# A two-expert gated attention kernel: the gates' scratch from PSUM to SBUF, their operations moved by a step at the end

## The chip, the cores and the metric

One NeuronCore of a Trainium2 chip. The metric is the device time of one execution in microseconds. An execution is also profiled; its times are those of the views below. The engines are TensorE (PE), VectorE (DVE), ScalarE (ACT), GpSimd (POOL) and SyncE (SP, which only issues DMAs here). A semaphore is what one engine counts up and another waits on; each engine works through its own list strictly in order, so whatever waits holds all that stands behind it.

## What is computed

`x` is 4096 rows of 256. After a layer norm `xn`, the result is `x + s * g`:

```python
q, k, v = xn @ Wq.T + bq, xn @ Wk.T + bk, xn @ Wv.T + bv
qk = q @ k.T                                    # 4096 x 4096
theta = 0.5 + 0.2*sigmoid(qk) + 0.15*tanh(qk) + 0.1*relu(qk)
s = (softmax(theta) @ v) @ Wo.T + bo
top_gates, top_idx = top_k(softmax(xn @ gate_w.T + gate_b), 2)
y = sum of the 2 chosen experts' outputs (xn @ expert_w[e].T + expert_b[e]), each times its gate
g = silu(y)
```

## The kernel before, in words

The first 250 us (roughly) make the layer norm, the keys and values, the expert choice and the expert outputs, which lie in DRAM (`ys_dram`). The rest is the attention, with this change inside it.

**Chunks and steps.** The queries go in `NB` = 16 batches j of 256 rows, the keys in `CPB` = 8 chunks of 512, so there are `NS` = 128 chunks, numbered s = 8j + c. Every float32 product is made of three passes of high and low parts. All four engines run through the same loop over steps s = 7 to 139, each writing its own part of it; in step s they treat different chunks:

- TensorE: `score(s)` (L718, 24 matmuls into one half of `ps_s`), then `weigh(s - 12)` (L1011, 24 matmuls p times v into `ps_o`, for the last batch into `last_o`, which lies in `ps_s`).
- ScalarE: `tanh_half` of chunk s (L733), exp of chunk s - 10 in its ring buffer (L1096), `p_hi`, the rounded part of the exp (L1101), `tanh_full` (L737). `p_hi` and `p_lo` have two buffers, so p_hi of chunk e waits until weigh e - 2 is done (`pv_done`).
- VectorE: running maximum (L745, L742 in a batch's first chunk), `add_relu` (L748), `theta` (L753). With a batch's last chunk it folds the maximum (L1180); a step later TensorE transposes that (`maxima`, L1039), VectorE reduces it to `row_max` (L1167), TensorE spreads it (L1063), and ScalarE copies it to `top_z` (`shift_rows`, L1077).
- GpSimd: subtracts `top_z` from chunk s - 9 (L1209) and makes `p_lo` of chunk s - 10 (L1215). For the last batch, where VectorE has no scores left, VectorE does both: the shift (`shift_last`, L1150) from chunk 120 on and `low_last` (L1157) from chunk 118 on.

**The tail.** The last score is chunk 127. Steps 128 to 139 hold only exps, p_hi, shifts, p_lo and weighs 116 to 127, and gates.

**The gates.** Tile i = 2j + q (q = 0, 1) is one of the 32 tiles of 128 rows. Its gate needs two rows of expert outputs, which GpSimd gathers into `yg[:, q, 0]` and `yg[:, q, 1]` (L1201, in the chunks 4 to 7 of the batch's steps; the two of a tile in following steps). Then there are four operations on 128x256: ScalarE's first product (`weigh_first`, L1072), into `ps_w[:, 0]`; VectorE's `mix` (L1115), second product plus the first; ScalarE's tanh (`gate_tanh`, L1081), into `ps_w[:, 1]`; and VectorE's `gate` (L1120). The weights hold a factor that makes (tanh(z) + 1) * z the silu. `ps_w` is a single buffer in PSUM, so the product of tile i waits for the gate of tile i - 1 (`g_done`, L1071). `outputs(j)` (L1122) then multiplies the weighed values by both and adds x; the last batch's is `last_outputs` (L1135).

The steps of these: the first product in step `scale_step(j, q)` = 8j + 15 + q, behind the step's exp and p_hi. Mix, tanh and gate all stand one step later: mix first in VectorE's step, tanh ahead of the exp in ScalarE's, gate last in VectorE's but for the outputs. For batch 14 that is the products in steps 127 and 128 and the rest in 128 and 129; for batch 15, 135 and 136, and 136 and 137.

Below, exp 118 means the exp of chunk 118, and likewise for the others.

Of the kernel before, what the change touches and what calls it, by code (L numbers as in the profile page):

```python
# [9 lines left out]
ALU = mybir.AluOpType  # L10
ACT = mybir.ActivationFunctionType
AX = mybir.AxisListType

P = 128
S = 4096
D = 256
# [3 lines left out]
GT = 2  # L20
# [24 lines left out]
NB = S // GW  # L45
KPC = 4
CPB = NT // KPC
NS = NB * CPB
# [10 lines left out]
def after(engine, semaphore, count):  # L59
    if count > 0:  # L60
        engine.wait_ge(semaphore, count)
# [27 lines left out]
def build(nc, x, wq, wk, wv, wo_t, small, gate_0, expert_rows, expert_0, bo, out):  # L89
# [6 lines left out]
    with ctx:  # L96
# [3 lines left out]
        def ps(name, shape, where):  # L100
            return where.enter_context(nc.psum_tensor(name, shape, F32))
# [13 lines left out]
        weight = sb("weight", [P, NT, 2])  # L115
# [131 lines left out]
        with nc.Block() as block:  # L247
# [696 lines left out]
            with ExitStack() as ph:  # L944
                yg = sb("yg", [P, GT, 2, D], F32, ph)
# [7 lines left out]
                rinv = sb("rinv", [P, 2, 1], F32, ph)  # L953
                ring += [sb(f"ring{n}", [P, KPC, GW], F32, ph) for n in range(EARLY, RING)]
                ps_m = ps("ps_m", [P, 2, GW], ph)
                ps_w = ps("ps_w", [P, 2, D], ph)
                ps_o = ps("ps_o", [P, 2, BANK], ph)

                x_loaded, out_stored = [sem("x_loaded0"), sem("x_loaded1")], [sem("out_stored0"), sem("out_stored1")]
# [4 lines left out]
                y1_done, mix_done, tanh_done, g_done = map(sem, ("y1_done", "mix_done", "tanh_done", "g_done"))  # L964
# [9 lines left out]

                def scale_step(j, q):
                    return CPB * j + PV_LAG + 3 + q

                @block.sync
                def _(sp):
# [30 lines left out]
                def _(pe):  # L1010
# [32 lines left out]
                    for s in range(EARLY, NS + PV_LAG):  # L1043
                        j, c = s // CPB, s % CPB
                        if s < NS:
                            if c == 0:
                                if j == 1:
                                    pe.wait_ge(y_out, NU)
                                    busy(ps_o[:, 0, 0:P], 16)
                                pe.wait_ge(xq_loaded[j % 2], 32 * (j // 2 + 1))  # L1050
                            pe.wait_ge(b_done, s - 1)
                            score(s)
                        if c == 0 and j < NB:
                            maxima(j)
                        if s >= PV_LAG:
                            weigh(s - PV_LAG)
                        if s == NS:
                            maxima(j)
                        if c == 0 and j <= NB:
                            pe.wait_ge(max_done, j)  # L1060
                            after(pe, top_done, j - 1)
                            for q in range(GT):
                                mm = nc.tensor.transpose(ps_m[:, 1, q * P:(q + 1) * P], row_max[:, q].broadcast_to([P, P]), ident[:])  # L1063
                            mm.then_inc(top_ready, 1)

                @block.scalar
                def _(act):
                    def weigh_first(j, q):
                        i = GT * j + q
                        act.wait_ge(yg_loaded[q], 32 * (j + 1))  # L1070
                        after(act, g_done, i)  # L1071
                        nc.scalar.activation(ps_w[:, 0], yg[:, q, 0], ACT.Identity, scale=weight[:, i, 0:1]).then_inc(y1_done, 1)  # L1072

                    def shift_rows(j):
                        act.wait_ge(top_ready, j)
                        after(act, d_done, CPB * (j - 2))
                        nc.scalar.copy(top_z[:, (j - 1) % 2, 0, :], ps_m[:, 1, :]).then_inc(top_done, 1)  # L1077

                    def gate_tanh(i):
                        act.wait_ge(mix_done, i + 1)  # L1080
                        nc.scalar.activation(ps_w[:, 1], yg[:, i % GT, 1], ACT.Tanh).then_inc(tanh_done, 1)  # L1081

                    for s in range(EARLY, NS + PV_LAG):
                        j, c, e = s // CPB, s % CPB, s - EXP_LAG
                        if s < NS:
                            tanh_half(act, s)
                        for q in range(GT):
                            if (s - scale_step(0, q) - 1) % CPB == 0 and s > scale_step(0, q):
                                gate_tanh(GT * ((s - scale_step(0, q) - 1) // CPB) + q)
                        if 0 <= e < NS:  # L1090
                            if e < LAST:
                                act.wait_ge(d_done, e + 1)
                            else:
                                act.wait_ge(d_last, e - LAST + 1)
                            er = ring[e % RING]
                            nc.scalar.activation(er[:], er[:], ACT.Exp, scale=0.1).then_inc(exp_done, 1)  # L1096
                            if s == NS:
                                shift_rows(j)
                            act.wait_ge(exp_done, e + 1)
                            after(act, pv_done, e - PBUF + 1)  # L1100
                            nc.scalar.copy(p_hi[:, e % PBUF], er[:]).then_inc(p_hi_done, 1)  # L1101
                        if s < NS:
                            tanh_full(act, s)
                        if c == 0 and j < NB:
                            shift_rows(j)
                        for q in range(GT):
                            if (s - scale_step(0, q)) % CPB == 0 and s >= scale_step(0, q):
                                weigh_first((s - scale_step(0, q)) // CPB, q)

                @block.vector  # L1110
                def _(dve):
                    def mix(i):
                        dve.wait_ge(y1_done, i + 1)
                        g = yg[:, i % GT, 1]
                        nc.vector.scalar_tensor_tensor(g, g, weight[:, i, 1:2], ps_w[:, 0], ALU.mult, ALU.add).then_inc(mix_done, 1)  # L1115

                    def gate(i):
                        dve.wait_ge(tanh_done, i + 1)
                        g = yg[:, i % GT, 1]
                        nc.vector.scalar_tensor_tensor(g, ps_w[:, 1], 1.0, g, ALU.add, ALU.mult).then_inc(g_done, 1)  # L1120

                    def outputs(j):  # L1122
                        dve.wait_ge(pv_done, CPB * (j + 1))
# [35 lines left out]

                    for s in range(EARLY, NS + PV_LAG):  # L1160
                        j, c = s // CPB, s % CPB
                        for q in range(GT):
                            if (s - scale_step(0, q) - 1) % CPB == 0 and s > scale_step(0, q):
                                mix(GT * ((s - scale_step(0, q) - 1) // CPB) + q)
                        if c == 0 and j <= NB:
                            dve.wait_ge(zt_ready, j)
                            nc.vector.tensor_reduce(row_max[:], ps_m[:, 0].rearrange("p (q n) -> p q n", q=GT), AX.X, ALU.max  # L1167
# [5 lines left out]
                        if s < NS:  # L1173
# [3 lines left out]
                            if c == CPB - 1:  # L1177
# [1 line left out]
                                after(dve, zt_ready, j)  # L1179
                                nc.vector.tensor_reduce(zfold[:], zmax[:].rearrange("p k q -> p q k"), AX.X, ALU.max  # L1180
                                                        ).then_inc(folded, 1)
                        for q in range(GT):
                            if (s - scale_step(0, q) - 1) % CPB == 0 and s > scale_step(0, q):
                                gate(GT * ((s - scale_step(0, q) - 1) // CPB) + q)
                        if s >= PV_LAG and (s - PV_LAG) % CPB == CPB - 1:
                            if s - PV_LAG < NS - 1:
                                outputs((s - PV_LAG) // CPB)
# [73 lines left out]
```

## Time and profile before

| | |
|---|---|
| device time, three runs | 970.92, 974.2, 980.51 us (median 974.2) |
| device time of the profiled execution | 972.68 us |
| its span, first to last instruction | 970.5 us |
| mean granted TensorE clock (of full speed) | 0.991 |
| busy: PE, DVE, ACT, POOL | 923.4, 670.5, 627.8, 714.3 us |

The view by window gives how long each engine was busy in a stretch; the timeline lists instructions with start and duration, and in brackets how long the engine had stood idle before one and what released it. A "landing" is a DMA's last byte, counted from its issue.

### The profile page before, as it was taken

The page shows a single profiled execution, that of the slowest core. Times are in us where ns is not written, and L with a number is a line of the kernel's source. Part 1 is how long each engine was busy: PE and PEld are TensorE (multiplying, and loading weights), DVE is VectorE, ACT ScalarE, POOL GpSimd, SP SyncE. Part 2 cuts the span into 40 slices and gives each one's busy share as a digit, 9 for nine tenths or more (in the row PEclk, how much of TensorE's full clock was granted, in tenths as well). Part 3 has the DMA queues.
Part 4 walks back from the last instruction along what each step waited for, and adds up shares of the span by engine and source line. Part 5 has one row for each costly group of instructions (what it writes and reads, how often), then busy time and mean ns, then how long its engine had stood idle before and what let it go on. Part 6 is the DMA issues. An engine that isn't in the chain of part 4 may idle for free.

```text
span 970.5 us, 18978 instructions
## 1 busy us (share of the span) xinstructions
PE 923.4 (95%) x7556; PEld 910.6 (94%) x7556; DVE 670.5 (69%) x866; ACT 627.8 (65%) x777; POOL 714.3 (74%) x430
## 2 busy tenths in 40 slices
PE   5898979998899999999999999999999999999977
PEld 5888878988899999999999999999999999999977
DVE  7668664425777777777777777776767776767775
ACT  2664335544776767777767767677767676777654
POOL 2776720001899989989898989898989898999831
PEclk9899999999999999999999999999999999999999
DMA  9876447673011110101010101010101011110101
GB/s 309 274 249 205 153 138 246 213 235 109 11 34 34 33 52 16 61 6 61 13 54 23 50 22 45 23 45 28 39 28 39 31 36 34 34 34 12 39 17 44
DMA packets 53864, 75.94 MB, mean 78 GB/s; under 512 B 6034, under 2 KB 35219, under 8 KB 53395
## 3 DMA queue, kind: packets, MB, share of 16 engines
q1 hardware_dynamic: 41728, 47.72, 16.0%
q0 software_dynamic: 6144, 16.79, 5.5%
q10 hardware_dynamic: 5906, 10.24, 2.8%
q8 instruction: 60, 0.98, 0.4%
q14 instruction: 26, 0.20, 0.1%
HBM read 39.60 MB, written 35.13 MB: 77 GB/s over the span
## 4 chain that ended last, share of the span: by engine, by line
PE 78%; DVE 6%; ACT 6%; DMA 6%; issue 3%; POOL 1%; ACTq 0%; SPq 0%; DVEq 0%
PE ps_s L726 36%; PE ps_o L1028 12%; PE ps_o L1029 11%; PE ps_o L1030 11%; DMA expert_out_scratch<-y_sb 4%; PE ps_y L794 1%; PE ps_v L455 1%; ACT y_sb L828 1%; DMA x_all<-in_x 1%; ACT x_all L204 1%; DVE ring L748 1%; PE ps_v L442 1%; DVE p_lo L1157 1%; PE ps_x L195 1%; ACT th L733 1%
## 5 line engine op out<-in xcount | busy, mean ns | idle before, releaser
L1209 POOL TENSOR_TENSOR ring<-ring,top_z 128x1024 f32<-128x1024 f32 x120 | 289.6, 2414 | 110.0 <-ACT top_z L1077 109.0
L1215 POOL TENSOR_TENSOR p_lo<-ring,p_hi 128x1024 fp32r<-128x1024 f32 x118 | 285.0, 2415 | 53.2 <-ACT p_hi L1101 53.2
L726 PE MATMUL ps_s<-xq_hi,k_hi 128*128 128x256 f32 x1008 | 287.3, 285 | 10.6 <-DVE ring L753 8.8
L726 PE MATMUL ps_s<-xq_lo,k_hi 128*128 128x256 f32 x1008 | 285.6, 283 | 0.0
L726 PE MATMUL ps_s<-xq_hi,k_lo 128*128 128x256 f32 x1008 | 285.5, 283 | 0.0
L1028 PE MATMUL ps_o<-vals,p_hi 128*128 128x258 f32 x960 | 273.6, 285 | 3.0 <-DVE p_lo L1157 3.0
L1029 PE MATMUL ps_o<-vals,p_hi 128*128 128x256 f32 x960 | 271.5, 283 | 0.0
L1030 PE MATMUL ps_o<-vals,p_lo 128*128 128x258 f32 x960 | 271.1, 282 | 0.0
L753 DVE SCALAR_TENSOR_TENSOR ring<-ps_s,ring 128x1024 f32<-128x1024 f32 x126 | 153.8, 1221 | 124.5 <-ACT ps_s L737 124.5
L726 PEld LDWEIGHTS ps_s<-xq_hi,k_hi 128*128 128x128 f32 x1008 | 193.1, 192 | 12.0 <-DVE ring L753 9.8
L1101 ACT CAST p_hi<-ring 128x1024 fp32r<-128x1024 f32 x128 | 134.5, 1051 | 107.0 <-PE ps_o L1030 104.0
L726 PEld LDWEIGHTS ps_s<-xq_hi,k_lo 128*128 128x128 f32 x1008 | 193.6, 192 | 0.0
L726 PEld LDWEIGHTS ps_s<-xq_lo,k_hi 128*128 128x128 f32 x1008 | 193.3, 192 | 0.0
L733 ACT ACTIVATE th<-ps_s 128x1024 f32<-128x1024 f32 x126 | 129.6, 1028 | 98.2 <-PE ps_s L726 96.7
L1028 PEld LDWEIGHTS ps_o<-vals,p_hi 128*128 128x128 f32 x960 | 182.3, 190 | 3.4 <-DVE p_lo L1157 3.4
L745 DVE SCALAR_TENSOR_TENSOR zmax<-ps_s,zmax 128x1024 f32<-128x1024 f32 x110 | 134.7, 1224 | 69.7 <-ACT th L733 69.6
L1030 PEld LDWEIGHTS ps_o<-vals,p_lo 128*128 128x128 f32 x960 | 182.7, 190 | 0.0
L1029 PEld LDWEIGHTS ps_o<-vals,p_hi 128*128 128x128 f32 x960 | 182.5, 190 | 0.0
L748 DVE SCALAR_TENSOR_TENSOR ring<-ps_s,th 128x1024 f32<-128x1024 f32 x126 | 152.9, 1214 | 0.0
L1096 ACT ACTIVATE ring<-ring 128x1024 f32<-128x1024 f32 x128 | 134.5, 1051 | 2.1 <-DVE ring L1150 2.0
L737 ACT ACTIVATE ps_s<-ps_s 128x1024 f32<-128x1024 f32 x126 | 126.8, 1006 | 8.5 <-DVE ring L748 8.4
L429 POOL DMA_INDIRECT expert_rows_scratch<-x_all,slot x64 | 66.1, 1033 | 27.3 <-issue 24.7
(212 smaller groups left out, 1163.1 us busy)
## 6 DMA issues: line engine op xcount, KB each, us to landing
xr<-expert_rows_scratch SPq DMA_DIRECT2D x39, 256.0 KB, 3.4
expert_out_scratch<-y_sb ACTq DMA_DIRECT2D x39, 256.0 KB, 3.3
xn_t_scratch<-k_hi SPq DMA_DIRECT2D x16, 256.0 KB, 2.9
xn_t_scratch<-k_lo SPq DMA_DIRECT2D x16, 256.0 KB, 3.7
xq_hi<-xn_t_scratch SPq DMA_DIRECT2D x16, 256.0 KB, 2.6
xq_lo<-xn_t_scratch SPq DMA_DIRECT2D x16, 256.0 KB, 2.9
x_in<-in_x SPq DMA_DIRECT2D x32, 128.0 KB, 2.0
out_y<-x_in SPq DMA_DIRECT2D x32, 128.0 KB, 1.9
```

Source lines behind the costliest of these rows:

```text
L726: mm = nc.tensor.matmul(chunk_ps(s)[:, kt, :], left, right, start=n == 0, stop=n == 3 * KD - 1)
L733: nc.scalar.activation(th[:], chunk_ps(s), ACT.Tanh, scale=0.5).then_inc(th_done, 1)
L745: nc.vector.scalar_tensor_tensor(zmax[:], chunk_ps(s), 0.0, zmax[:], ALU.max, ALU.max).then_inc(c_done, 1)
L748: nc.vector.scalar_tensor_tensor(ring[s % RING][:], chunk_ps(s), 0.0, th[:], ALU.max, ALU.add).then_inc(a_done, 1)
L753: nc.vector.scalar_tensor_tensor(er[:], chunk_ps(s), 1.5, er[:], ALU.mult, ALU.add).then_inc(b_done, 1)
L1028: nc.tensor.matmul(o[:, 0:VW], hi, v[:, 0:VW], start=begin, stop=False, skip_group_check=True)
L1029: nc.tensor.matmul(o[:, 0:D], hi, v[:, VW:VW + D], start=False, stop=False, skip_group_check=True)
L1030: mm = nc.tensor.matmul(o[:, 0:VW], lo, v[:, 0:VW], start=False, stop=end, skip_group_check=True)
L1096: nc.scalar.activation(er[:], er[:], ACT.Exp, scale=0.1).then_inc(exp_done, 1)
L1101: nc.scalar.copy(p_hi[:, e % PBUF], er[:]).then_inc(p_hi_done, 1)
L1209: nc.gpsimd.tensor_tensor(ring[d % RING][:], ring[d % RING][:], top_z[:, d // CPB % 2].broadcast_to([P, KPC, GW]), ALU.subtract).then_inc( ...
L1215: nc.gpsimd.tensor_tensor(p_lo[:, e % PBUF], ring[e % RING][:], p_hi[:, e % PBUF].bitcast(F32), ALU.subtract).then_inc(p_lo_done, 1)
```

## The change

`ps_w` is gone. The first product is written over its own input `yg[:, q, 0]`, the tanh over it in turn, so both inputs of mix and gate now lie in SBUF, and the product's wait on `g_done` falls away. In steps below 128 all stands where it stood. From step 128 on: mix is one step behind the product, as before, but last in VectorE's step; tanh is two steps behind the product and last in ScalarE's step; gate is three steps behind the product. The last maximum (j = 16) is spread by TensorE in step 129, behind weigh 117, instead of in 128, and ScalarE copies it behind exp 119 instead of exp 118.

```diff
-                ps_w = ps("ps_w", [P, 2, D], ph)
+                def tanh_step(j, q):
+                    return scale_step(j, q) + (1 if scale_step(j, q) + 1 < NS else 2)
+
+                def gate_step(j, q):
+                    return scale_step(j, q) + (1 if scale_step(j, q) + 1 < NS else 3)
+
+                def tiles_at(step, s):
+                    return [(j, q) for j in range(NB) for q in range(GT) if step(j, q) == s]
+
+                def mix_step(j, q):
+                    return scale_step(j, q) + 1
...
-                        if c == 0 and j <= NB:
+                        if c == 0 and j < NB or s == NS + 1:
                             pe.wait_ge(max_done, j)
...
-                        after(act, g_done, i)
-                        nc.scalar.activation(ps_w[:, 0], yg[:, q, 0], ACT.Identity, scale=weight[:, i, 0:1]).then_inc(y1_done, 1)
+                        nc.scalar.activation(yg[:, q, 0], yg[:, q, 0], ACT.Identity, scale=weight[:, i, 0:1]).then_inc(y1_done, 1)
...
-                        nc.scalar.activation(ps_w[:, 1], yg[:, i % GT, 1], ACT.Tanh).then_inc(tanh_done, 1)
+                        nc.scalar.activation(yg[:, i % GT, 0], yg[:, i % GT, 1], ACT.Tanh).then_inc(tanh_done, 1)
...
-                        for q in range(GT):
-                            if (s - scale_step(0, q) - 1) % CPB == 0 and s > scale_step(0, q):
-                                gate_tanh(GT * ((s - scale_step(0, q) - 1) // CPB) + q)
+                        if s < NS:
+                            for j2, q in tiles_at(tanh_step, s):
+                                gate_tanh(GT * j2 + q)
...
-                            if s == NS:
+                            if s == NS + 1:
                                 shift_rows(j)
...
-                        for q in range(GT):
-                            if (s - scale_step(0, q)) % CPB == 0 and s >= scale_step(0, q):
-                                weigh_first((s - scale_step(0, q)) // CPB, q)
+                        if s >= NS:
+                            for j2, q in tiles_at(tanh_step, s):
+                                gate_tanh(GT * j2 + q)
+                        for j2, q in tiles_at(scale_step, s):
+                            weigh_first(j2, q)
...
-                        nc.vector.scalar_tensor_tensor(g, g, weight[:, i, 1:2], ps_w[:, 0], ALU.mult, ALU.add).then_inc(mix_done, 1)
+                        nc.vector.scalar_tensor_tensor(g, g, weight[:, i, 1:2], yg[:, i % GT, 0], ALU.mult, ALU.add).then_inc(mix_done, 1)
...
-                        nc.vector.scalar_tensor_tensor(g, ps_w[:, 1], 1.0, g, ALU.add, ALU.mult).then_inc(g_done, 1)
+                        nc.vector.scalar_tensor_tensor(g, yg[:, i % GT, 0], 1.0, g, ALU.add, ALU.mult).then_inc(g_done, 1)
...
+                        if s < NS:
+                            for j2, q in tiles_at(mix_step, s):
+                                mix(GT * j2 + q)
...
+                        if s >= NS:
+                            for j2, q in tiles_at(mix_step, s):
+                                mix(GT * j2 + q)
+                        for j2, q in tiles_at(gate_step, s):
+                            gate(GT * j2 + q)
```

ScalarE's list in steps 128 to 130, before. `ring10` holds chunk 118, `ring11` 119, `ring0` 120; L1072 is the first product of tile 29, L1081 the tanhs of tiles 28 and 29, in brackets what is waited for:

```order
L1081 ACTIVATE ps_w<-yg 128x256 [waits mix_done]
L1096 ACTIVATE ring10<-ring10 128x1024 [waits d_done]
L1077 COPY top_z<-ps_m 128x256 [waits d_done,top_ready]
L1101 CAST p_hi<-ring10 128x1024 [waits pv_done,exp_done]
L1072 ACTIVATE ps_w<-yg,weight 128x256 [waits g_done,yg_loaded1]
L1081 ACTIVATE ps_w<-yg 128x256 [waits mix_done]
L1096 ACTIVATE ring11<-ring11 128x1024 [waits d_done]
L1101 CAST p_hi<-ring11 128x1024 [waits pv_done,exp_done]
```

The same place with the change (L1107 exp, L1112 p_hi, L1083 product, L1088 top_z, L1092 tanh):

```order
L1107 ACTIVATE ring10<-ring10 128x1024 [waits d_done]
L1112 CAST p_hi<-ring10 128x1024 [waits pv_done,exp_done]
L1083 ACTIVATE yg<-yg,weight 128x256 [waits yg_loaded1]
L1107 ACTIVATE ring11<-ring11 128x1024 [waits d_done]
L1088 COPY top_z<-ps_m 128x256 [waits d_done,top_ready]
L1112 CAST p_hi<-ring11 128x1024 [waits pv_done,exp_done]
L1092 ACTIVATE yg<-yg 128x256 [waits mix_done]
L1107 ACTIVATE ring0<-ring0 128x1024 [waits d_last]
L1112 CAST p_hi<-ring0 128x1024 [waits pv_done,exp_done]
```

The tanhs have moved behind p_hi 119 and p_hi 120, and the copy to top_z behind exp 119. VectorE's list from p_lo 126 on (`ring6`), before; L1115 is the mix and L1120 the gate, of tiles 30 and 31:

```order
L1115 SCALAR_TENSOR_TENSOR yg<-yg,weight,ps_w 128x256 [waits y1_done]
L1150 TENSOR_TENSOR ring7<-ring7,top_z 128x1024 [waits b_done,top_done]
L1157 TENSOR_TENSOR p_lo<-ring6,p_hi 128x1024 [waits pv_done,p_hi_done]
L1120 SCALAR_TENSOR_TENSOR yg<-ps_w,yg 128x256 [waits tanh_done]
L1115 SCALAR_TENSOR_TENSOR yg<-yg,weight,ps_w 128x256 [waits y1_done]
L1157 TENSOR_TENSOR p_lo<-ring7,p_hi 128x1024 [waits pv_done,p_hi_done]
L1120 SCALAR_TENSOR_TENSOR yg<-ps_w,yg 128x256 [waits tanh_done]
```

With the change (L1163 shift, L1170 p_lo, L1128 mix, L1133 gate):

```order
L1163 TENSOR_TENSOR ring7<-ring7,top_z 128x1024 [waits b_done,top_done]
L1170 TENSOR_TENSOR p_lo<-ring6,p_hi 128x1024 [waits pv_done,p_hi_done]
L1128 SCALAR_TENSOR_TENSOR yg<-yg,weight 128x256 [waits y1_done]
L1170 TENSOR_TENSOR p_lo<-ring7,p_hi 128x1024 [waits pv_done,p_hi_done]
L1128 SCALAR_TENSOR_TENSOR yg<-yg,weight 128x256 [waits y1_done]
L1133 SCALAR_TENSOR_TENSOR yg<-yg 128x256 [waits tanh_done] x2
```

Both gates now stand behind the last p_lo, and no mix ahead of p_lo 126.

## Rows read from the trace of the kernel before

**Rows 1.** Busy us and count of each engine, clock, DMA, by window: 250 to 900.
```profile
250.00:900.00 650.00, 650.00 (x5438) 650.00 (x5437) 471.87 (x491) 466.78 (x519) 590.62 (x282) 1.00 0.11 34
```

**Rows 2.** Timeline of PE in the tail: start, duration, form, idle before, releaser.
```profile
925.58 0.43 PE L1063 MATMUL ps_m<-ident,row_max 128*128 128x128 f32 x2 [1.34 <-DVE row_max L1167]
...
929.93 0.39 PE L1028 MATMUL ps_o<-vals,p_hi 128*128 128x258 f32 x1 [1.05 <-DVE p_lo L1157]
...
935.09 0.39 PE L1028 MATMUL ps_o<-vals,p_hi 128*128 128x258 f32 x1 [1.99 <-DVE p_lo L1157]
...
946.17 0.39 PE L1028 MATMUL ps_s<-vals,p_hi 128*128 128x258 f32 x1 [0.68 <-DVE p_lo L1157]
...
958.77 0.39 PE L1028 MATMUL ps_s<-vals,p_hi 128*128 128x258 f32 x1 [0.86 <-DVE p_lo L1157]
...
963.93 0.39 PE L1028 MATMUL ps_s<-vals,p_hi 128*128 128x258 f32 x1 [2.00 <-DVE p_lo L1157]
...
966.79 0.28 PE L1030 MATMUL ps_s<-vals,p_lo 128*128 128x258 f32 x1
```

**Rows 3.** Timeline of ACT in the tail.
```profile
925.22 0.39 ACT L1081 ACTIVATE ps_w<-yg 128x256 f32<-128x256 f32 x1 [1.64 <-DVE yg L1115]
925.55 1.04 ACT L1096 ACTIVATE ring<-ring 128x1024 f32<-128x1024 f32 x1
926.49 0.35 ACT L1077 COPY top_z<-ps_m 128x256 f32<-128x256 f32 x1
...
930.31 0.48 ACT L1072 ACTIVATE ps_w<-yg,weight 128x256 f32<-128x256 f32 x1 [2.51 <-DVE yg L1120]
...
939.83 1.05 ACT L1101 CAST p_hi<-ring 128x1024 fp32r<-128x1024 f32 x1 [2.24 <-PE ps_o L1030]
```

**Rows 4.** Timeline of DVE in the tail: p_lo 118, shift 120, p_lo 119.
```profile
927.83 2.05 DVE L1157 TENSOR_TENSOR p_lo<-ring,p_hi 128x1024 fp32r<-128x1024 f32 x1 [2.30 <-ACT p_hi L1101]
...
931.22 1.22 DVE L1150 TENSOR_TENSOR ring<-ring,top_z 128x1024 f32<-128x1024 f32 x1
933.81 1.23 DVE L1157 TENSOR_TENSOR p_lo<-ring,p_hi 128x1024 fp32r<-128x1024 f32 x1 [1.38 <-ACT p_hi L1101]
```

**Rows 5.** Groups of DVE's instructions by form, the mix: busy us, mean ns.
```profile
L1115 DVE SCALAR_TENSOR_TENSOR yg<-yg,weight,ps_w 128x256 f32<-128x256 f32 x32 | 15.1, 471 | 1.2 <-ACT ps_w L1072 1.2
```

**Rows 6.** Timeline of POOL in the tail.
```profile
925.40 0.97 POOL L1201 DMA_INDIRECT yg<-expert_out_scratch,y_row  x1 [0.16 <-issue]
926.38 2.40 POOL L1209 TENSOR_TENSOR ring<-ring,top_z 128x1024 f32<-128x1024 f32 x1
...
945.00 1.94 POOL L1201 DMA_INDIRECT yg<-expert_out_scratch,y_row  x1 [0.30 <-issue]
```

**Rows 7.** Timeline of DVE, POOL and PE at a batch boundary (the one near 507 us).
```profile
507.09 0.47 DVE L1115 SCALAR_TENSOR_TENSOR yg<-yg,weight,ps_w 128x256 f32<-128x256 f32 x1
507.47 0.42 DVE L1167 TENSOR_REDUCE row_max<-ps_m 128x2 f32<-128x256 f32 x1
...
511.59 1.23 DVE L753 SCALAR_TENSOR_TENSOR ring<-ps_s,ring 128x1024 f32<-128x1024 f32 x1 [1.10 <-ACT ps_s L737]
...
505.27 2.42 POOL L1215 TENSOR_TENSOR p_lo<-ring,p_hi 128x1024 fp32r<-128x1024 f32 x1
507.85 0.96 POOL L1201 DMA_INDIRECT yg<-expert_out_scratch,y_row  x1 [0.16 <-issue]
508.82 2.43 POOL L1209 TENSOR_TENSOR ring<-ring,top_z 128x1024 f32<-128x1024 f32 x1
...
509.35 0.38 PE L1063 MATMUL ps_m<-ident,row_max 128*128 128x128 f32 x2
```

**Rows 8.** The gathers (L1201): landing of the one at 925.40, then of all from 900 us.
```profile
DMA to landing us min/median/max: 3.6/3.6/3.6
...
DMA to landing us min/median/max: 2.7/2.8/5.5
```

**Rows 9.** The view by window, as rows 1, from 935 to 937.
```profile
935.00:937.00 2.00, 1.91 (x10) 1.91 (x11) 2.00 (x4) 1.28 (x2) 0.00 (x0) 0.60 0.00 0
```

More of the change, by code:

```diff
@@ L1161, in _ @@
                         j, c = s // CPB, s % CPB
-                        for q in range(GT):
-                            if (s - scale_step(0, q) - 1) % CPB == 0 and s > scale_step(0, q):
-                                mix(GT * ((s - scale_step(0, q) - 1) // CPB) + q)
+                        if s < NS:
+                            for j2, q in tiles_at(mix_step, s):
+                                mix(GT * j2 + q)
                         if c == 0 and j <= NB:
@@ L1181, in _ @@
                                                         ).then_inc(folded, 1)
-                        for q in range(GT):
-                            if (s - scale_step(0, q) - 1) % CPB == 0 and s > scale_step(0, q):
-                                gate(GT * ((s - scale_step(0, q) - 1) // CPB) + q)
+                        if s >= NS:
[3 more added lines that the diff above has]
+                            gate(GT * j2 + q)
                         if s >= PV_LAG and (s - PV_LAG) % CPB == CPB - 1:
```

## The prediction

> **What bounds the kernel now.** I read the busy time by window first. From 250 to 900 us TensorE is busy in all of 650.00 us, at full clock [rows 1]. There a step of the attention loop is 24 score and 24 weigh matmuls, and whatever VectorE, ScalarE or GpSimd save beside it is worth nothing, as long as none of them gets later than its slack. Only two things can move the time: a new TensorE wait in that stretch, or the tail behind the last score, from about 918 us.
>
> The timeline of TensorE in the tail shows where it restarts after a wait [rows 2]. It stands still 1.34 us ahead of the last maximum's spreading, then 1.05, 1.99, 0.68, 0.86 and 2.00 us ahead of a weigh, together 7.9 us, the five last ones on VectorE's low part of p (L1157). A weigh runs 24 matmuls: the four between 946.17 and 957.91 (958.77 less the 0.86) take 2.93 us each. So the tail is a chain ScalarE exp, ScalarE p_hi, VectorE p_lo, TensorE, and everything queued ahead of those operations on the two engines counts.
>
> What is queued there is the gate work. On ScalarE, tanh of tile 28 waits 1.64 us for the mix and stands ahead of exp 118, and the first product of tile 29 waits 2.51 us for VectorE's gate of tile 28, because both use the one ps_w; behind it stand tanh 29 and exp 119 [rows 3]. On VectorE the shift of chunk 120 starts at 931.22 though top_z was written by 926.84, since the mix of tile 29 is queued ahead of it [rows 3, 4]. The same pattern returns at tiles 30 and 31 and gives the 0.86 and 2.00.
>
> **The change, part by part.**
>
> *Scratch in SBUF.* 32 first products, 32 mixes, 32 tanhs and 32 gates stay. The wait of the product on the gate before it goes. In the tail that is the 2.51 us. In the middle it is worth nothing, TensorE being full.
>
> *Price of the scratch.* A mix took 471 ns with one input in PSUM (x32, [rows 5]). With both in SBUF the nearest row without GpSimd beside it is the shift, 1.22 us for 1024 columns [rows 4], which is a little over a nanosecond a column, so 0.3 to 0.5 us; I take 0.45, no change. With GpSimd beside it the one row of this trace is the p_lo at 927.83: 2.05 us instead of the 1.23 of its twin at 933.81, while GpSimd's subtraction ran from 926.38 to 928.78 [rows 4, 6]. It ended 1.1 us behind that one's end, as if it had waited for it. The Trainium skill says so outright ("SBUF — State Buffer", "SBUF: two separate sides"): a VectorE operation with two SBUF inputs and a GpSimd one that reads SBUF share a port pair by an exclusive lock, and the later one blocks until the first is through. It speaks against this change, as mix and gate had one PSUM input before and now have two in SBUF; the row bears it out once.
>
> So I price the lock for every mix and gate in the middle. At a batch boundary [rows 7] mix 0 starts at 507.09 while GpSimd's p_lo runs from 505.27 to 507.69. It would start at 507.69, 0.6 late, and push row_max (507.47 to 507.89) to about 508.5. TensorE spreads row_max at 509.35, so 0.8 us of slack remain of 1.4. The first gate, behind the 1.22-us operations, would meet GpSimd's 508.82 to 511.25 and end near 511.7, beside a theta that waits for ScalarE until 511.59; TensorE wants that theta two score blocks later. By the other end (no lock) it costs nothing. Either way TensorE does not wait: 0 for the 14 batches. GpSimd in turn is held up to 4 x 0.45 = 1.8 us a batch; it is idle for 650 - 590.62 us over the 14 batches [rows 1], 4.2 us each, so this is hidden too, and I take 0.
>
> *Head of the tail.* ScalarE is free at 925.22 - 1.64 = 923.58, so exp 118 starts there instead of at 925.55, and p_hi 118, with top_z's copy gone from between, near 924.7. VectorE takes p_lo 118 at 925.75 and ends it near 927.0 instead of 929.88. Weigh 117 no longer stands behind the spreading; it waits only for GpSimd's last p_lo, which ended just ahead of the gather at 925.40 [rows 6], so it starts near 925.3, not 925.8. Then comes the spreading (0.2 us) and weigh 118 without a wait, to about 931.7 instead of 933.1.
>
> *The new late part.* Moving the spreading puts top_z behind exp 119. And the product of tile 29, ahead of exp 119 on ScalarE, now meets its own gather: issued at 925.40 and landed 3.6 us later, at 929.0 [rows 6, 8]; before, the wait on the gate hid that. Exp 119 also needs GpSimd's shift of chunk 119, which ended at 928.78 and slips behind VectorE's p_lo 118 by up to half a microsecond. Then, from the landing L: product 0.33, exp 0.94 to top_z (925.55 to 926.49, [rows 3]), copy 0.38, shift 120 of VectorE 1.15, p_lo 119 1.22: weigh 119 at L + 4.1. L = 929.0 gives 933.1. GpSimd issued one gather while VectorE ran two-input operations: 1.94 us instead of 0.97, and the longest landing of the tail is 5.5 us [rows 6, 8]. That would be L = 930.9 and weigh 119 at 935.0. I take 933.7, nearer to the first, as this gather starts 0.3 us before p_lo 118 does: against 935.09 a gain of 1.4, bounds 2.0 and 0.1.
>
> *The outputs of batch 14.* The gate of tile 29 now stands between p_lo 121 and the outputs, which stand ahead of p_lo 122, for which TensorE waited 0.68 [rows 2]: a loss of 0.4 us, the length of a gate.
>
> *The end.* No gate work is left ahead of exp 126, p_lo 126, exp 127 or p_lo 127 that waits for another engine. The 0.86 and the 2.00 go. p_hi (1.05, [rows 3]) and p_lo (1.22) with their starts take about 2.4 us from the end of the weigh two before, under the 2.93 of a weigh, so TensorE sets the pace: from 957.91 two more weighs end at 963.8 instead of 967.1 [rows 2]. Gain 3.3. The last gates move behind p_lo 127 and have the last weigh to hide under. The gathers of batch 15 wait for the outputs of batch 14, as before, and come with them; the products of tiles 30 and 31 stand where they stood, some us behind their landings.
>
> *Sum.* 1.4 - 0.4 + 3.3 = 4.3 us. From the profiled execution's 972.68 us (span 970.5) that is 968.4; from the median of the three runs, 974.2, it would be 969.9. I name 969.0.
>
> *The clock.* It was granted at 0.60 from 935 to 937 us, after TensorE had stood still for 1.99 us [rows 9], so partly at 1.2 GHz; weigh 119 took from 935.09 until p_hi 121, which waits for its end, started at 939.83 [rows 3]: 4.7 us, about 1.5 more than the 3.17 of weigh 118 (929.93 to 933.10). The new stop ahead of weigh 119 is about 2.0 us, the same size, so I let the drop stay.
>
> **Rivals.**
>
> *The clock stays up.* The stops ahead of it are fewer (2.0 us, not 1.34, 1.05 and 1.99), and the 2.00 near the end stretched no weigh: the last one ran from 963.93 to 967.07 [rows 2]. Then 1.5 more come off: 972.68 - 5.8 = 966.9.
>
> *The gather holds the tail.* The 5.5-us landing comes true, weigh 119 starts at 935.0 and the gain there is 0.1: 972.68 - 3.0 = 969.7. For it: GpSimd's 1.94-us issue. Against: the median of the eight gathers from 900 us on is 2.8 us [rows 8].
>
> *The mixes lose their turn in the middle (slower).* If mix 0, held at 507.09, is not let in at 507.69 but behind GpSimd's next subtraction at 511.25, row_max is 4.2 us late, 2.8 more than its slack, and TensorE stands 2.8 us in each of 14 batches: +39 - 4 = about 1008. It decides from 1.4 us of lateness on; half of that price would already be near 988. Between the two lies a mild form, some half a microsecond a batch: +7 - 4.3 = 975.4. Against both: GpSimd's gather, not a subtraction, stands next there, and VectorE's blocked p_lo got its turn at once when GpSimd ended. The Trainium skill (same page, "Who interferes with whom") has the second one to issue block only until the first finishes; by that the slack holds, and no row here shows it for a mix.
>
> *Nothing changes,* because ps_w's wait returns as another: covered by the gather case, whose lower end is 972.
>
> **How the numbers follow.** Forecast (969.0) 0.50, clock stays up 0.20, gather 0.17, mild lock 0.08, strong lock 0.05. The likeliest one's own range is 966 to 971. The whole range, 963.0 to 977.0, adds the clock, the mild lock and the spread of the runs themselves (970.92 to 980.51 before). About 1% (9.7 us) is what a measurement can tell from no change. All the waits of the tail are 7.9 us, so faster by over 1% needs the full gain and luck: 0.07. Slower by over 1% is the strong lock: 0.06. Within 1%: 0.87.
>
> **What would show it.** Right: TensorE busy throughout 250 to 900; no wait ahead of the spreading or weigh 118; one near 2 us ahead of weigh 119, released by p_lo 119, with ScalarE's product of tile 29 released by the gather; the stop ahead of weigh 122 grown to about 1.1; none behind it. Lock right: VectorE's mixes at the boundaries longer than 471 ns wherever GpSimd subtracts. Wrong: a TensorE wait on row_max or theta before 900, or one left ahead of weigh 126 or 127.

## The result, and the profile after

The changed kernel takes 1012.95 us (median of four runs, 1009.64 to 1014.66) against 973.73 before: a ratio of 1.0393, 95% interval 1.0347 to 1.044. It is slower by about 39 us, where 969.0 us was forecast and 977.0 was the upper end of the range. The profiled execution took 1014.66 us, its span is 1012.8.

I look first at the middle, where nothing was to change. The view by window of the kernel after, with the columns of [rows 1]:

```profile
250.00:900.00 650.00, 621.57 (x5096) 618.75 (x5095) 516.80 (x462) 443.05 (x489) 555.69 (x264) 0.98 0.11 32
```

TensorE stands still for 28.4 of 650 us and issues 342 matmuls fewer than before. The view of waits, TensorE's from 245 us on (us in total, times, longest):

```profile
PE ps_s L726 <- DVE ring L753: 30.4, 15, 2.7
PE ps_o L1040 <- DVE p_lo L1170: 2.6, 1, 2.6
PE ps_o L1040 <- POOL p_lo L1230: 1.1, 1, 1.1
PE ps_s L1040 <- DVE p_lo L1170: 1.0, 1, 1.0
```

Fifteen times a score waits for a theta; the first of these (2.65 us at 252.90) lies ahead of the first gate, and the kernel before waits there too (1.51 at 243.76, 1.43 at 248.32). The other fourteen are 27.8 us. The last three lines are the whole tail. VectorE's groups by form show what makes theta late; L1133 is the gate, L1128 the mix:

```profile
L1133 DVE SCALAR_TENSOR_TENSOR yg<-yg 128x256 f32<-128x256 f32 x32 | 87.8, 2743 | 0.1
...
L1128 DVE SCALAR_TENSOR_TENSOR yg<-yg,weight 128x256 f32<-128x256 f32 x32 | 23.1, 720 | 0.0
```

A mix went from 471 ns [rows 5] to 720. The gate went from 0.4 us to 2.7 in the mean, and that mean hides two kinds. One batch boundary of the kernel after, VectorE, then GpSimd, then TensorE, from the timeline:

```profile
527.39 0.86 DVE L1128 SCALAR_TENSOR_TENSOR yg<-yg,weight 128x256 f32<-128x256 f32 x1
528.17 0.41 DVE L1180 TENSOR_REDUCE row_max<-ps_m 128x2 f32<-128x256 f32 x1
...
530.77 5.74 DVE L1133 SCALAR_TENSOR_TENSOR yg<-yg 128x256 f32<-128x256 f32 x1
536.43 1.21 DVE L753 SCALAR_TENSOR_TENSOR ring<-ps_s,ring 128x1024 f32<-128x1024 f32 x1
537.56 0.47 DVE L1128 SCALAR_TENSOR_TENSOR yg<-yg,weight 128x256 f32<-128x256 f32 x1
...
540.22 0.41 DVE L1133 SCALAR_TENSOR_TENSOR yg<-yg 128x256 f32<-128x256 f32 x1
...
528.12 0.97 POOL L1216 DMA_INDIRECT yg<-expert_out_scratch,y_row  x1 [0.16 <-issue]
529.11 2.40 POOL L1224 TENSOR_TENSOR ring<-ring,top_z 128x1024 f32<-128x1024 f32 x1
531.46 2.41 POOL L1230 TENSOR_TENSOR p_lo<-ring,p_hi 128x1024 fp32r<-128x1024 f32 x1
533.85 2.37 POOL L1224 TENSOR_TENSOR ring<-ring,top_z 128x1024 f32<-128x1024 f32 x1
540.59 2.43 POOL L1230 TENSOR_TENSOR p_lo<-ring,p_hi 128x1024 fp32r<-128x1024 f32 x1 [4.38 <-ACT p_hi L1112]
...
537.69 0.39 PE L726 MATMUL ps_s<-xq_hi,k_hi 128*128 128x256 f32 x1 [1.95 <-DVE ring L753]
```

The first gate of the batch lasts 5.74 us. It begins inside one GpSimd subtraction and ends 0.29 us after the end of the third (533.85 + 2.37 = 536.22); the three follow each other without a gap. The mix at 527.39 also begins inside a subtraction, but what follows that one is a gather, and it is through in 0.86 us. The second mix and gate (0.47, 0.41) meet an idle GpSimd. Theta (L753) stands behind the long gate, and TensorE waits 1.95 us. All 14 batches of the middle have this gate, 5.73 to 5.76 us.

The rest is the clock. In the view by window of the kernel after:

```profile
550.00:600.00 50.00, 48.02 (x402) 47.81 (x401) 40.51 (x41) 34.92 (x39) 42.85 (x22) 1.00 0.11 33
600.00:650.00 50.00, 48.03 (x390) 47.83 (x389) 39.18 (x36) 33.39 (x38) 41.91 (x21) 0.97 0.11 33
```

Both windows hold one wait of about 2 us and 48.0 us of busy time, but the second has 12 matmuls fewer at a granted clock of 0.97: part of it went at 1.2 GHz. The first mixes of the batches stand at 527.39, 576.01, 624.63 and 674.75, so a batch takes 48.6 us, or 50.1 with such a piece, against 46.4 before. From the first (281.18) to the last (920.91) it is 49.2 in the mean: 2.8 more, and 14 times that is 39 us. In this execution the last score ended at 964.61 instead of 918.24. The 7 us beyond the 39 are mostly there already at the first mix (281.18 instead of 275.10); the traces of the experiments below, with the same instructions up to there, have it anywhere from 271.7 to 280.1.

The tail, from the end of the last score to the end of the last weigh, went from 48.8 us (918.24 to 967.07) to 44.8. TensorE's restarts there, from the timeline of the kernel after, answer to [rows 2]:

```profile
971.68 0.39 PE L1040 MATMUL ps_o<-vals,p_hi 128*128 128x258 f32 x1 [1.07 <-POOL p_lo L1230]
...
980.49 0.48 PE L1040 MATMUL ps_o<-vals,p_hi 128*128 128x258 f32 x1 [2.56 <-DVE p_lo L1170]
...
991.86 0.39 PE L1040 MATMUL ps_s<-vals,p_hi 128*128 128x258 f32 x1 [0.97 <-DVE p_lo L1170]
```

Three stops instead of six, none in the last 17 us of the tail. What the one at 980.49 consists of stands in the timeline of ScalarE, VectorE and GpSimd (L1083 the product of tile 29, L1128 the mix of 28, L1216 the gather of 29):

```profile
970.96 1.05 ACT L1112 CAST p_hi<-ring 128x1024 fp32r<-128x1024 f32 x1
976.33 0.51 ACT L1083 ACTIVATE yg<-yg,weight 128x256 f32<-128x256 f32 x1 [4.32 <-DMA yg<-expert_out_scratch,y_row]
976.74 1.04 ACT L1107 ACTIVATE ring<-ring 128x1024 f32<-128x1024 f32 x1
...
972.04 1.23 DVE L1170 TENSOR_TENSOR p_lo<-ring,p_hi 128x1024 fp32r<-128x1024 f32 x1 [0.53 <-ACT p_hi L1112]
973.18 2.61 DVE L1128 SCALAR_TENSOR_TENSOR yg<-yg,weight 128x256 f32<-128x256 f32 x1
...
971.78 0.97 POOL L1216 DMA_INDIRECT yg<-expert_out_scratch,y_row  x1 [0.16 <-issue]
972.77 2.74 POOL L1224 TENSOR_TENSOR ring<-ring,top_z 128x1024 f32<-128x1024 f32 x1
```

ScalarE stands 4.32 us for the gather, which landed 4.5 us after its issue, not the 3.6 of [rows 8].

### The profile page after: what moved, and what is told of

It reads as the page before. It is cut to its first block, busy times and chain, and to the rows that moved or that the text cites. A ratio compares the mean times of both kernels' runs of the same rounds, so it can differ in the third digit from the quotient of the medians.

```text
span 1012.8 us, 18947 instructions
## 1 busy us (share of the span) xinstructions
PE 943.2 (93%) x7556; PEld 928.2 (92%) x7556; DVE 749.4 (74%) x866; ACT 631.6 (62%) x777; POOL 713.3 (70%) x430
## 4 chain that ended last, share of the span: by engine, by line
POOL 44%; issue 24%; PE 14%; DMA 7%; DVE 6%; ACT 4%; POOLq 0%; SPq 0%; ACTq 0%; DVEq 0%
POOL p_lo L1230 25%; POOL ring L1224 14%; POOL yg L1216 5%; DMA expert_out_scratch<-y_sb 5%; PE ps_s L726 4%; PE ps_v L455 1%; ACT y_sb L828 1%; PE ps_y L794 1%; PE ps_v L442 1%; DMA x_all<-in_x 1%; DVE ring L748 1%; ACT x_all L204 1%; PE ps_r L468 1%; PE ps_o L1040 1%; PE ps_x L195 1%
## 5 line engine op out<-in xcount | busy, mean ns | idle before, releaser
L726 PE MATMUL ps_s<-xq_hi,k_hi 128*128 128x256 f32 x1008 | 293.6, 291 | 39.3 <-DVE ring L753 36.2
L726 PE MATMUL ps_s<-xq_hi,k_lo 128*128 128x256 f32 x1008 | 290.9, 289 | 0.0
L726 PE MATMUL ps_s<-xq_lo,k_hi 128*128 128x256 f32 x1008 | 290.6, 288 | 0.0
L726 PEld LDWEIGHTS ps_s<-xq_hi,k_hi 128*128 128x128 f32 x1008 | 197.8, 196 | 43.5 <-DVE ring L753 40.1
L753 DVE SCALAR_TENSOR_TENSOR ring<-ps_s,ring 128x1024 f32<-128x1024 f32 x126 | 153.8, 1221 | 101.8 <-ACT ps_s L737 101.8
L726 PEld LDWEIGHTS ps_s<-xq_hi,k_lo 128*128 128x128 f32 x1008 | 198.7, 197 | 0.0
L726 PEld LDWEIGHTS ps_s<-xq_lo,k_hi 128*128 128x128 f32 x1008 | 198.4, 197 | 0.0
L1112 ACT CAST p_hi<-ring 128x1024 fp32r<-128x1024 f32 x128 | 134.5, 1050 | 90.6 <-PE ps_o L1042 86.2
L1107 ACT ACTIVATE ring<-ring 128x1024 f32<-128x1024 f32 x128 | 134.3, 1049 | 1.9 <-DVE ring L1163 1.8
L1133 DVE SCALAR_TENSOR_TENSOR yg<-yg 128x256 f32<-128x256 f32 x32 | 87.8, 2743 | 0.1
```

The lines of the kernel that those rows point to most:

```text
L726: mm = nc.tensor.matmul(chunk_ps(s)[:, kt, :], left, right, start=n == 0, stop=n == 3 * KD - 1)
L753: nc.vector.scalar_tensor_tensor(er[:], chunk_ps(s), 1.5, er[:], ALU.mult, ALU.add).then_inc(b_done, 1)
```

## The experiments

My theory after this: a VectorE operation with two inputs in SBUF, held by a GpSimd subtraction, is not let in between two that follow each other without a gap, but at GpSimd's first stop. Rivals: the new order of the tail costs the time; every operation with two SBUF inputs pays a price of its own; or the hold has a fixed length.

**Which part of the change.** The scratch alone, each operation in its old step:

```diff
-                        after(act, g_done, i)
-                        nc.scalar.activation(ps_w[:, 0], yg[:, q, 0], ACT.Identity, ...
+                        nc.scalar.activation(yg[:, q, 0], yg[:, q, 0], ACT.Identity, ...
-                        nc.scalar.activation(ps_w[:, 1], yg[:, i % GT, 1], ACT.Tanh) ...
+                        nc.scalar.activation(yg[:, i % GT, 0], yg[:, i % GT, 1], ACT.Tanh) ...
```

> The scratch goes to SBUF, every operation stays in the step it had before. Theory (a VectorE operation with two SBUF inputs gets in only when GpSimd stops between two operations): the first gate of each batch lasts 5.7 us as with the whole change, TensorE waits about 2 us a batch for theta, and without the new order of the tail, which won about 4 us, the time is 1013 + 4 = 1017 us. Rival (the new order, the steps of tanh, gate and spreading, slowed the kernel): 974 us.

1013.63 us, ratio 1.0427 (1.0379 to 1.0476), first gates 5.7 us in all 14 batches. The order of the tail is not the cause; the rival falls. The tail of this run is 45.9 us, not the 48.8 of the kernel before: most of what the whole change wins there (44.8) comes with the scratch alone. No stop is longer than 1.72 us, and the matmuls of weigh 119 keep their pace.

**Which operation.** One half of the scratch back in PSUM at a time (`ps_w` is declared again, and what reads the half reads it there):

```diff
-                        nc.scalar.activation(yg[:, i % GT, 0], yg[:, i % GT, 1], ACT.Tanh) ...
+                        after(act, g_done, i)
+                        nc.scalar.activation(ps_w[:, i % GT], yg[:, i % GT, 1], ACT.Tanh) ...
```

> The change with one thing undone: the tanh goes to PSUM again, one place for each of the two tiles, so the gate has one SBUF input and the mix still two (tanh waits for the gate before it, since both places share a bank). Theory: all gates 0.41 us, the first mixes 0.9 us because GpSimd issues a gather after the operation that they wait for, TensorE full in the middle, the tail 3 to 4 us shorter than before: 969 to 971 us. Rival (every operation with two SBUF inputs pays, mixes as gates): 990 us or more.

969.66 us, 0.9953 (0.9924 to 0.9983). The gates are 0.41 us again. The expectation missed two things: the tail, which is 43.5 us and so 5.4 shorter than before, with weigh 119 at its full pace, and the second mixes. VectorE and GpSimd at a boundary of this run:

```profile
518.07 3.48 DVE L1130 SCALAR_TENSOR_TENSOR yg<-yg,weight 128x256 f32<-128x256 f32 x1
521.48 1.21 DVE L745 SCALAR_TENSOR_TENSOR zmax<-ps_s,zmax 128x1024 f32<-128x1024 f32 x1
...
516.49 2.42 POOL L1232 TENSOR_TENSOR p_lo<-ring,p_hi 128x1024 fp32r<-128x1024 f32 x1
518.88 2.39 POOL L1226 TENSOR_TENSOR ring<-ring,top_z 128x1024 f32<-128x1024 f32 x1
524.12 2.44 POOL L1232 TENSOR_TENSOR p_lo<-ring,p_hi 128x1024 fp32r<-128x1024 f32 x1 [2.85 <-ACT p_hi L1114]
```

With the gate no longer held, the second mix comes earlier, meets two subtractions in a row and lasts until 0.28 us behind the second. So a mix is held just as a gate is. But this one costs nothing: behind the first gate no score of the middle waits.

```diff
-                        nc.scalar.activation(yg[:, q, 0], yg[:, q, 0], ACT.Identity, ...
+                        after(act, mix_done, i)
+                        nc.scalar.activation(ps_w[:, q], yg[:, q, 0], ACT.Identity, ...
```

> The other half undone: the first product goes to PSUM, the tanh stays in SBUF, so the mix has one SBUF input and the gate two. Theory: mixes 0.47 us, the first gates 5.7 us as with the whole change, 1012 to 1014 us. Rival (mix and gate share the price): near 990 us.

1008.55 us, 1.0377 (1.0328 to 1.0426). Mixes 0.47 us, first gates 6.1 to 6.2: they begin 0.4 us sooner in the same GpSimd operation and end at the same place in its list. The time is below the 1012 to 1014 expected, but the interval overlaps with that of the whole change. So the gate's second SBUF input alone makes the loss.

**What ends the hold.** GpSimd is made to stop, in the step of the first gate, at one place or one operation later:

```diff
                         if 0 <= e < LOW_LAST:
+                            for j2, q in tiles_at(gate_step, s):
+                                if q == 0 and s < NS:
+                                    pool.wait_ge(g_done, GT * j2 + 1)
```

> The change as it is, but in the step of a batch's first gate GpSimd waits for that gate ahead of its p_lo. Theory (the port is given at the first stop of GpSimd): the gate lasts the rest of GpSimd's shift plus its own time, about 1.2 us instead of 5.7, TensorE no longer waits for theta, and the time is 969 to 972 us. Rival (the gate in SBUF is slow by itself): the gate keeps 5.7 us, GpSimd is late too, and the time is over 1013 us.

969.79 us, 0.9957 (0.9922 to 0.9992). The gate and GpSimd in this run:

```profile
507.17 1.06 DVE L1133 SCALAR_TENSOR_TENSOR yg<-yg 128x256 f32<-128x256 f32 x1
...
505.51 2.43 POOL L1224 TENSOR_TENSOR ring<-ring,top_z 128x1024 f32<-128x1024 f32 x1
508.31 2.43 POOL L1233 TENSOR_TENSOR p_lo<-ring,p_hi 128x1024 fp32r<-128x1024 f32 x1 [0.37 <-DVE yg L1133]
```

A stop of 0.37 us on GpSimd takes 4.7 us off the gate, and TensorE is busy in all 650.00 us of the middle.

The same run shows that the theory is too simple. Its second mix, and what GpSimd does behind the p_lo at 508.31:

```profile
509.46 1.56 DVE L1128 SCALAR_TENSOR_TENSOR yg<-yg,weight 128x256 f32<-128x256 f32 x1
510.70 2.60 POOL L1224 TENSOR_TENSOR ring<-ring,top_z 128x1024 f32<-128x1024 f32 x1
```

This mix meets the p_lo that ends at 510.74, and the next subtraction follows without a gap. Yet it ends at 511.02, 0.28 us behind the p_lo: it was let in between the two, and the second one lasted 2.60 us instead of 2.4. In the four runs with this stop of GpSimd's (this one and three of those below) all 56 second mixes of the middle get in so, with 1.2 to 1.6 us. In the three runs with two SBUF inputs of the mix, a first gate that isn't held and no such stop, all 42 last 3.35 to 3.5. What is different is that the p_lo here began behind a stop of GpSimd's own, and that the mix mostly comes 0.4 us earlier in it, 1.15 us behind its start and not 1.6. No run separates these two, though the gates of the run with the product in PSUM, held through three operations, came as early, 1.2 us behind the start of theirs.

```diff
                         if 0 <= d < LAST:
+                            for j2, q in tiles_at(gate_step, s - 1):
+                                if q == 0 and s < NS:
+                                    pool.wait_ge(g_done, GT * j2 + 1)
```

> The change, but GpSimd waits for the batch's first gate one operation later, ahead of the next step's shift, so one whole subtraction (2.4 us) is let through. Theory (VectorE gets in at the first stop): the gate lasts 0.7 + 2.4 + 0.3 = 3.4 us, between the 1.05 of the earlier stop and the 5.7 without one. Theta is then about 2.4 us later than without a blocked gate, at the limit of its slack of 2.4 us: TensorE waits 0 to 0.5 us a batch, 969 to 978 us. Rival (a held operation is let in at a fixed time or by chance): gates as long as before, 1013 us.

974.05 us, 1.0001 (0.9978 to 1.0024): gates of 3.40 to 3.42 us, and a batch takes 46.8 us instead of 46.4. So the first gate lasts 1.05, 3.40 or 5.74 us with GpSimd's next stop behind one, two or three operations, a step of one subtraction (2.4) each. A fixed length falls. And a gate that is 3.0 us longer costs 0.4 us a batch, which is about the limit of what the slack of theta hides; one that is 5.3 longer costs 2.8.

**Without a stop, by place.** All scratch in SBUF, the first gate one step later:

```diff
-                    return scale_step(j, q) + (1 if scale_step(j, q) + 1 < NS else 3)
+                    return scale_step(j, q) + ((2 if q == 0 else 1) if scale_step(j, q) + 1 < NS else 3)
```

> The change as it is, all scratch in SBUF, but each batch's first gate one step later, beside the second, where GpSimd stands idle ahead of its p_lo. Theory (what GpSimd does next decides): both gates take 0.4 to 1 us, TensorE is full, 968 to 971 us; the second mix may take up to 3.5 us as it did with the tanh in PSUM, which its slack hides. Rival (a gate with two SBUF inputs costs 5.7 us wherever it stands beside GpSimd's work): 1010 us.

968.62 us, 0.996 (0.9928 to 0.9992). The two gates take 0.75 us together, the second mixes 3.5, hidden. The same operations in the same memory cost some 40 us at one place in VectorE's list and none at the next.

**The tail.** On the kernel with GpSimd's stop, whose tail is 45.07 us, first the spreading back in step 128, then the product of tile 29 a step later, then both:

```diff
-                        if c == 0 and j < NB or s == NS + 1:
+                        if c == 0 and j <= NB:
...
-                            if s == NS + 1:
+                            if s == NS:
                                 shift_rows(j)
```

> The change with GpSimd's stop (as in the run that made it), and the last maximum spread in step 128 as before the change, copied behind exp 118. If the spreading a step on helps: the tail from the last score to the last weigh's end grows over 45.1 us, because weigh 117 waits for row_max again. If the late copy to top_z costs more than that: weigh 119 no longer waits for copy and shift, only for exp 119, p_hi and p_lo; it starts about 0.4 us sooner, and the tail is as long or a little shorter. By time the two are within 1 us of 969.8: same.

965.57 us, 0.9939 (0.9917 to 0.9961). The tail is 42.05 us, 3.0 less, which neither branch expected: weigh 119 does not stop at all. TensorE's first stops and the gather in this run:

```profile
926.26 0.43 PE L1075 MATMUL ps_m<-ident,row_max 128*128 128x128 f32 x2 [0.95 <-DVE row_max L1180]
...
931.06 0.39 PE L1040 MATMUL ps_o<-vals,p_hi 128*128 128x258 f32 x1 [1.50 <-DVE p_lo L1170]
...
926.52 0.97 POOL L1216 DMA_INDIRECT yg<-expert_out_scratch,y_row  x1 [0.16 <-issue]
...
929.92 0.51 ACT L1083 ACTIVATE yg<-yg,weight 128x256 f32<-128x256 f32 x1 [1.88 <-DMA yg<-expert_out_scratch,y_row]
```

The gather lands after 3.4 us instead of 4.8, and top_z is copied ahead of exp 119. Counted from the end of the last score, weigh 117 starts at 7.1 us in both runs: with the spreading a step on it waits for GpSimd's p_lo 117 instead. Weigh 118 had started 1.6 us sooner with the spreading a step on (10.2 instead of 11.75), but weigh 119 starts at 14.7 here and started at 16.2 there, 1.4 us later. The other 1.6 us of the 3.0 are the clock: it fell to about half (0.52 from 931 to 933 us, so mostly 1.2 GHz) behind the 2.85-us stop of the kernel with the long tail, whose weigh 119 took 4.5 us, and did not fall here (1.00), where it took 2.9.

Why the gather landed sooner stays open. That p_lo 118 and the mix no longer run beside its issue (VectorE's p_lo 118 begins 1.56 us behind the start of the issue, not 0.24) is the obvious reason, but the next run has both beside it again, and there it landed after 2.7 us.

```diff
-                    return CPB * j + PV_LAG + 3 + q
+                    return CPB * j + PV_LAG + 3 + q + (1 if (j, q) == (NB - 2, 1) else 0)
...
-                    return scale_step(j, q) + (1 if scale_step(j, q) + 1 < NS else 3)
+                    return scale_step(j, q) + (1 if scale_step(j, q) + 1 < NS else 2 if (j, q) == (NB - 2, 1) else 3)
```

> The change with GpSimd's stop, and the first product of tile 29 one step later, behind exp 119 and p_hi 119 instead of ahead, so that the wait for its gather holds nothing that TensorE needs. Theory (that wait of 4.6 us is what TensorE waits for ahead of weigh 119): exp 119 starts when GpSimd's shift of chunk 119 ends, about 1.1 us sooner, the stop ahead of weigh 119 shrinks from 2.9 to about 1.7 us, and the tail from 45.1 to 44.0 us or, if the clock now stays up, 42.5. By time 967 to 969. Rival (GpSimd's own shift 119, held up by VectorE's p_lo 118 and mix, is as late): no change.

967.76 us, 0.9929 (0.9897 to 0.996). The stop ahead of weigh 119 is 1.34 us, the clock stays up, the tail is 42.08. Confirmed: the product's wait for the landing was what held up weigh 119; now ScalarE's exp 119 waits for GpSimd's shift 119.

Both edits together, on the same kernel with GpSimd's stop (the copy to top_z and the gate of tile 29 move as in the two runs above):

```diff
-                        if c == 0 and j < NB or s == NS + 1:
+                        if c == 0 and j <= NB:
...
+                    return CPB * j + PV_LAG + 3 + q + (1 if (j, q) == (NB - 2, 1) else 0)
```

> Both tail edits at once on the change with GpSimd's stop: the spreading in step 128 and the first product of tile 29 a step later. Theory: in the run with the early spreading exp 119 started at 930.34, 0.4 us behind the end of GpSimd's shift 119 at 929.91, so taking the product away frees at most 0.4 us, and that weigh stands behind the blocked p_lo 118 (2.93 us) anyway: the tail stays 42.0 us, 964 to 968 us. Rival (the two gains of about 3 us add up): a tail near 39 to 40 us, 962 to 964 us.

967.25 us, 0.9952 (0.993 to 0.9975), tail 42.13. The gains do not add up: weigh 119 starts 14.7 us behind the last score in all three of these runs, and the clock stays up in all three.

Last, without the added stop of GpSimd's: the first gate a step later, and the spreading in 128, with its copy behind exp 118.

```diff
-                    return scale_step(j, q) + (1 if scale_step(j, q) + 1 < NS else 3)
+                    return scale_step(j, q) + ((2 if q == 0 else 1) if scale_step(j, q) + 1 < NS else 3)
...
-                        if c == 0 and j < NB or s == NS + 1:
+                        if c == 0 and j <= NB:
```

> A candidate without GpSimd's stop: all scratch in SBUF, the first gate of each batch one step later, the last maximum spread in step 128. Theory: the second mix of each batch is held 3.5 us and hidden, the middle is full, the tail is 42 us as in the run with the early spreading: 964 to 968 us, ratio near 0.994. Rival (the held mix eats the slack in some batches): a microsecond or more longer than that run.

967.65 us, 0.9947 (0.9922 to 0.9972), tail 42.02, middle full. The seven versions whose first gate takes 1.07 us or less end at 0.993 to 0.996, with intervals that overlap, so that time does not tell them apart; the interval of each ends below 1, the kernel before.

## Why the prediction was wrong

**The step that failed is the price of the scratch.** It was read from one row: p_lo 118, held by a subtraction from 926.38 and ended 1.1 us behind its end [rows 4, 6]. From it I let a held operation in at the end of the operation that holds it, and had the first gate "meet GpSimd's 508.82 to 511.25 and end near 511.7". In that row GpSimd had nothing further to do, so it could not tell "at the end of that operation" from "at GpSimd's next stop". The timeline of the kernel before, right behind the subtraction at 508.82 of [rows 7], had the rest:

```profile
511.19 2.42 POOL L1215 TENSOR_TENSOR p_lo<-ring,p_hi 128x1024 fp32r<-128x1024 f32 x1
513.56 2.43 POOL L1209 TENSOR_TENSOR ring<-ring,top_z 128x1024 f32<-128x1024 f32 x1
...
515.29 0.28 PE L726 MATMUL ps_s<-xq_hi,k_hi 128*128 128x256 f32 x1
```

Another subtraction stood behind the first and a third behind that, and with the change the gate ended after three. **The slack was too large as well.** "Two score blocks later" was to cover the rest, but the score that waits for this theta began at 515.29, 2.5 us behind the theta's end (511.59 + 1.23), which is less than one block of 2.9. With the 1.10 us that VectorE stands ahead of this theta anyway, 3.6 us were hidden, and the gate had become 5.3 us longer.

**The rule.** The Trainium skill ("SBUF — State Buffer", "Who interferes with whom") names the conflict and says the second to issue blocks until the first finishes. The conflict is as stated: the gate met a subtraction and took 5.74 us, against 0.41 with one input in PSUM. The release is not always: the gate outlasted the operation that it met by two more. The measurement decides.

**The strong lock** was named, with a price of about 1008 us and a chance of 0.05, and the time is near it, but by another operation: it was to be the mix that loses its turn and row_max that TensorE waits for. The argument against it, that a gather stands next there, was right for the mix (0.86 us) and left out that a subtraction stands next for the gate. Its price of 2.8 us a batch came out at 2.8, by chance: 2.2 a batch for a wait of 1.95 and the restart, and 1.5 more in six of the 14 batches, where the matmuls went at half pace for some 4.5 us behind that wait (a granted clock of 0.61 from 635 to 639 us), which I had not priced in the middle.

**The tail** was right in size: 4.3 us forecast, 4.1 measured (48.8 to 44.8). By its terms: weigh 119 starts 15.9 us behind the last score's end instead of 16.85, a gain of 1.0 for 1.4, because the gather landed after 4.5 us instead of 3.6 (from the landing to weigh 119 it took 4.2 us for the 4.1 reckoned); the stop ahead of weigh 122 grew from 0.68 to 0.97, a loss of 0.3 for 0.4; the end won the 0.86 and the 2.00 with their restarts, 3.4 for 3.3, with no stop left. Weigh 117 did stop for 1.07 us, for GpSimd's p_lo 117: in place of the 1.34 for row_max, as reckoned. The clock fell once, as let stand. What was not seen is that the spreading a step on was no gain: taken back, the tail was 3.0 us shorter. The tail's forecast also counted on the new order for what the scratch alone gave in the main: the run with the scratch alone has 2.9 of the 4.1 us, about 1.5 of it from a weigh 119 that took 3.0 us and not the 4.5 of the kernel before.

**The chances.** Within 1% got 0.87, because one row made the middle look safe. The sign of being wrong was named, though: a TensorE wait on theta before 900 us, and that is what came.

## What to carry to other kernels

Before moving an operand from PSUM to SBUF, look at what GpSimd runs beside that operation, and at how many of its operations follow one another without a stop: the hold can be the whole run, not one of them. If it is longer than the slack, change the place of the operation, give GpSimd a wait there, or keep one input in PSUM; each cured it here. In a list as tight as this one, look also at how much later each reader can take its input: the operation that was held was hidden at 3.0 us and not at 5.3. A row that shows a conflict once shows its release only for the list that stood behind it.

## What the runs showed of the hardware

A VectorE operation with two SBUF inputs that meets a GpSimd subtraction is held at least to the end of that one. In the middle of the traces the next subtraction followed without a gap in 154 cases, and in 98 of them VectorE did not get in between the two: the first gate lasted 1.05, 3.40 and 5.74 us with GpSimd's next stop behind one, two and three of them. In the other 56, all behind a p_lo that GpSimd had begun after a stop of its own, it did. GpSimd's subtractions keep their 2.4 us while VectorE waits and take 2.6 when it gets in. A short GpSimd wait (0.37 us) or a gather lets VectorE in. In the other direction, a gather whose issue GpSimd begins just behind the start of a two-input VectorE operation is issued in 1.85 to 2.03 us instead of 0.97 (the last four gathers of the kernel after). The landing of tile 29's gather differed from 2.7 to 4.8 us between runs with the same VectorE operations beside it; why, no run shows, nor why GpSimd goes ahead of VectorE from one operation to the next.
